# Fetched rows of the last edge column by way of a staging buffer, with a destination that depends on the loop turn, in a five-layer graph network

## The chip, the cores and the metric

The kernel runs on 1 core of one Trainium2 chip. The metric is device time in microseconds, from one launch. Engine names: PE (TensorE), DVE (VectorE), ACT (ScalarE), POOL (GpSimd), SP (SyncE, which only issues transfers and handles registers and semaphores). A name with a q behind it (SPq) is the engine's own instruction sequencer.

## The reference

Five graph layers over 12,500 nodes and 412,500 edges (two directions of 200,000 drawn edges, and a loop at each node), sorted by target node; node rows have 64 numbers. In the four layers that matter here each edge fetches a row of its source node, weighs it and adds it to its target:

```python
# two relational attention layers (8 relations, 4 heads); a plain one has 1 and 1
xw = jnp.einsum('ni,rio->rno', x, W)
alpha = leaky_relu(qn[etype, dst] + kn[etype, src], 0.2)
ex = jnp.exp(alpha - segment_max(alpha, dst)[dst])
attn = ex / segment_sum(ex, dst)[dst]
agg = segment_sum(attn[:, :, None] * xw[etype, src].reshape(-1, H, hc // H), dst)
# fourth layer: rows weighed with a given number for each edge
node_repr = segment_sum(xw[etypes, src] * norm, dst)
# fifth layer: relu(h[dst] + edge_feats), summed by src, then a small network with a layer norm
```

## The kernel before

The layers are called CONV1, CONV2, GAT, RGCN and GINE. The first four build a table in HBM with one row for each node (and relation): 68 numbers in CONV1 and CONV2 (64 and 4 attention terms), 65 in GAT, 64 in RGCN. Then a loop goes over the edges. Each of the 128 partitions owns 3,224 edges in a row, cut into CH = 52 chunks of J = 62 columns, so a chunk has 62 x 128 edges. The loop runs 26 times, two chunks a turn; the chunk of number b in a turn uses slot b of the buffer G.

For each chunk and each layer of these four:

- GpSimd waits for `idx_ready` (the indices of the chunk stand in `idx`, and the slot is free) and gathers 61 of the 62 columns, each with one indirect DMA of 128 rows (L682). Its semaphore is `gathered`.
- SyncE fetches the last column (`ROWED = 1`) row by row, one DMA for each partition, 128 in all (L645). It has fetched the list of byte addresses of the chunk's rows from HBM into `row_list` (L633, for both chunks at the start of a loop turn), waits for the same `idx_ready` (L638) and for the list (L640), and then takes 32 addresses at a time into registers (L643), makes values of them (L644) and issues 32 DMAs, each straight to its place in the slot. Everything is written out: the body of one loop turn (L631) holds 256 such DMAs. Behind a chunk's rows SyncE issues one DMA that fills a part of `h_edge` with zeros for the last layer (L649).
- VectorE works through the chunk. In CONV1, CONV2 and GAT its L1991 is the first operation that reads G, behind waits for `gathered` and for two semaphores of SyncE's rows; L1952 writes the indices of the chunk after next and with them frees the slot (`idx_ready`). In RGCN L1895 reads G and L1899 frees the slot, and the rank work of that layer (L1808, L1860) stands between.
- ScalarE copies and stores the sums; TensorE works in GAT and RGCN.

An order between engines comes from semaphores alone; each engine runs its own instructions in the order of the program. The other SyncE lines that are spoken of: L565 and L568, the short loop that stores the tables, and L672, which stores the result in a loop of 7 turns, its source and its destination both at a place that depends on the turn.

Of the kernel before, what the change touches and what calls it, by code (L numbers as in the profile page):

```python
# [7 lines left out]
F32 = mybir.dt.float32  # L8
I32 = mybir.dt.int32
BF16 = mybir.dt.bfloat16  # L10
U8 = mybir.dt.uint8
# [4 lines left out]
P = 128  # L16
N = 12500
E = 412500
D = 64
REL = 8  # L20
HEADS = 4
NT = -(-N // P)
NP = NT * P
J = 62
CH = 52
# [19 lines left out]
CONV1, CONV2, GAT, RGCN, GINE = range(5)  # L45
# [19 lines left out]
PF = D // PIECES  # L65
ROWED = 1
RUN = 32
ROWS = 2 * P
ROW_GROUPS = [(P, P + 64), (P + 64, ROWS)]
ROW_KIND = {0: 0, 1: 0, 2: 1, 3: 2}  # L70
QUARTERS = 4
assert HI * LO == NP and NG % 2 == 0 and NQ == 2 * NG and GROUP == 2 * QUAD and FARTHER > NP
# [2 lines left out]
def row_in(l):  # L75
    return D + HEADS_OF[l]
# [10 lines left out]
class Steps:  # L87
# [6 lines left out]
    def done(self, instruction):  # L94
        instruction.then_inc(self.sem, 1)
        self.n += 1
        self.whole += 1
# [22 lines left out]
def build(nc, a, out):  # L120
    ctx = ExitStack()
    with ctx:
        ctx.enter_context(nc.allow_non_contiguous_dma(reason="a few columns of one number for each partition"))

        def sb(name, shape, dt=F32):
            return ctx.enter_context(nc.sbuf_tensor(name, shape, dt))

        def sem(name):
            return ctx.enter_context(nc.semaphore(name))
# [13 lines left out]
        h_edge = dram("h_edge", (EP, D))  # L143
        zeros_d = dram("zeros_d", (P, J * D))
# [3 lines left out]
        row_lists = dram("row_lists", (3 * CH, ROWS), I32)  # L148
# [20 lines left out]
        ones_b = sb("ones_b", [P, 1], BF16)  # L169
        prev_src = sb("prev_src", [P, 1])  # L170
        edge0 = sb("edge0", [P, 1])
        row_list = sb("row_list", [CH, ROWS], I32)
        iota_r = sb("iota_r", [P, REL])
        idx = sb("idx", [P, 2, J], I32)
        w_raw = sb("w_raw", [P, REL, D])
# [159 lines left out]
        low_in = [sem(f"low_in{k}") for k in range(2)]  # L335
        lists_ready = sem("lists_ready")
        lists_out = sem("lists_out")
        list_in = [sem(f"list_in{b}") for b in range(2)]
        rows_in = [[sem(f"rows_in{b}_{k}") for k in range(len(ROW_GROUPS))] for b in range(2)]
        dst_ready = sem("dst_ready")  # L340
        cnt_ready = sem("cnt_ready")
        cnt_out = sem("cnt_out")
# [23 lines left out]
        idx_ready = sem("idx_ready")  # L366
        gathered = {l: [sem(f"gathered{l}_{b}") for b in range(2)] for l in SUMMED}
        chunk_begun = sem("chunk_begun")
# [27 lines left out]
        big_zero = sem("big_zero")  # L396
# [90 lines left out]
        def slots(l):  # L487
            h = HEADS_OF[l]
            ri, ro = row_in(l), row_out(l)
            G = cut(0, 2, J1, ri)  # L490
            O = cut(at_o, J, ro)
            return h, G, O
# [16 lines left out]
        lists = wide[0:CH].rearrange("p a b -> p (a b)").bitcast(I32)  # L509
        list_src, list_type = lists[:, 0:ROWS], lists[:, ROWS:2 * ROWS]  # L510

        def row_place(l, b, k):
            j, p = divmod(k, P)
            return slots(l)[1][p:p + 1, b, J - 1 + j, :].bitcast(U8)

        def row_bytes(l, at):
            n = 4 * row_in(l)
            return tables[l].bitcast(U8).rearrange("n f -> (n f)")[bass.ds(at, n)].unsqueeze(0)

        def gathered_columns(l):  # L520
            return J - ROWED

        def row_group(k):
            return [lo <= k < hi for lo, hi in ROW_GROUPS].index(True)

        block = ctx.enter_context(nc.Block())

# [2 lines left out]
        def _(sp):  # L530
            part = lambda x: x.rearrange("(p j) -> p j", p=P)
# [18 lines left out]
            indices = [sp.alloc_register(f"row{k}") for k in range(RUN)]  # L550
# [2 lines left out]
            sp.dma_start(dst_f.rearrange("(p s) k -> p (s k)", p=P), dst_v).then_inc(idx_dram, 16)  # L553
            sp.dma_start(sub_last, sub_v).then_inc(idx_dram, 16)
            sp.wait_ge(lists_ready, 1)
            sp.dma_start(row_lists[0:CH, :], row_list[:, :]).then_inc(lists_out, 16)
            sp.dma_start(row_lists[CH:2 * CH, :], list_src).then_inc(lists_out, 16)
            sp.dma_start(row_lists[2 * CH:3 * CH, :], list_type).then_inc(lists_out, 16)
            for l in LAYERS:
                if l in TABLED:  # L560

                    w = REL_OF[l] * row_in(l)
# [13 lines left out]
                    if l in SOFT:  # L576

                        sp.wait_ge(free_a, NT * (l + 1) + 2)
                        k = q_cols(l)
# [12 lines left out]
                if l == GINE:  # L592
# [5 lines left out]
                    w = J * D  # L598
                    he = h_edge.rearrange("(p j) k -> p (j k)", p=P)
# [16 lines left out]
                h, G, O = slots(l)  # L616
                if h:
                    k = q_cols(l)
                    w = J * k
# [7 lines left out]
                    sp.wait_ge(stored[q], 16 * TURNS * (l + 1))  # L627
                if l == CONV1:
                    sp.wait_ge(lists_out, 48)
                mine = (P, ROWS)  # L630
                with sp.Fori(0, CH // 2) as i:  # L631
                    for b in range(2):
                        sp.dma_start(row_list[b:b + 1, mine[0]:mine[1]],  # L633
                                     row_lists[bass.ds(i * 2 + (CH * ROW_KIND[l] + b), 1),
                                               mine[0]:mine[1]]).then_inc(list_in[b], 16)
                    for b in range(2):
                        sp.wait_ge(idx_ready, i * 2 + ((CH + 2) * l + b + 1))
                        sp.sem_inc(chunk_begun, 1)  # L638
                        sp.wait_ge(list_in[b], i * 16 + 16 * (CH // 2 * l + 1))
                        sp.sem_inc(chunk_begun, 1)  # L640
                        for k0 in range(mine[0], mine[1], RUN):
                            n = min(RUN, mine[1] - k0)
                            sp.load(indices[0:n], row_list[b:b + 1, k0:k0 + n])  # L643
                            for k, row in enumerate([sp.snap(r) for r in indices[0:n]]):  # L644
                                sp.dma_start(row_place(l, b, k0 + k),  # L645
                                             row_bytes(l, row)).then_inc(rows_in[b][row_group(k0 + k)], 16)
                        he = h_edge.rearrange("(p j) k -> p (j k)", p=P)
                        w = J * D // QUARTERS
                        sp.dma_start(he[:, bass.ds(i * (2 * J * D) + (b * J * D + l * w), w)], zeros_d[:, 0:w]).then_inc(big_zero, 16)  # L649

            for b in range(2):
                sp.wait_ge(scat[b], 16 * J * (CH // 2))
# [5 lines left out]
            w = J * (D + 1)  # L658
# [636 lines left out]
        def _(dve):  # L1295
            s = Steps(dve, v)
            done, settle = s.done, s.settle
# [63 lines left out]
            dve.wait_ge(loaded, 16 * 9)  # L1361
            done(stt(out=list_type, in0=list_src, scalar=float(REL), in1=list_type, op0=ALU.mult, op1=ALU.add))
            settle()
            done(ts_(row_list[:, :], list_type, 4.0 * row_in(CONV1), None, ALU.mult))
            done(ts_(list_src, list_src, 4.0 * row_in(GAT), None, ALU.mult))
            settle()
            ts_(list_type, list_type, 4.0 * row_in(RGCN), None, ALU.mult).then_inc(lists_ready, 1)
# [336 lines left out]
            for l in LAYERS:  # L1704
                h, G, O = slots(l)
# [49 lines left out]
                    dve.wait_ge(qi_in, 16 * (l + 1))  # L1755
                which = src8 if rels > 1 else src1
                nth = l
                if l:
                    for b in range(2):
                        for part in range(len(ROW_GROUPS)):  # L1760
                            dve.sem_clear(rows_in[b][part])
                if l == RGCN:
                    dve.sem_inc(ew_free, 1)
                for b in range(2):
# [112 lines left out]
                def weighted_sums(i, b, at, ranks):  # L1877

                    done(dve.tensor_copy(EWP[:, 1:J1], cut(at_q, EPP)[:, bass.ds(at, J)]))
                    dve.wait_ge(r_scan, i * 8 + 4 * b + 4)  # L1880
                    done(dve.tensor_copy(G[:, b, 0, 0:D], OT[:, 0:D, J]))
                    if ranks:
                        spread(at + 2 * J, b)
                    settle()

                    def piece_step(m):
                        q = m // 2
                        if m % 2 == 0:
                            if q == 0:
                                dve.wait_ge(gathered[l][b], i * (16 * gathered_columns(l)) + 16 * gathered_columns(l))  # L1890
                                for part, (lo, hi) in enumerate(ROW_GROUPS):
                                    dve.wait_ge(rows_in[b][part], i * (16 * (hi - lo)) + 16 * (hi - lo))
                            elif not ranks:
                                dve.wait_ge(r_scan, i * 8 + (4 * b + q + 4))
                            done(tt(WG[0].rearrange("p (f j) -> p f j", f=PF), G[:, b, :, piece(q)].rearrange("p j f -> p f j"),  # L1895
                                    bc(EWP, 1, PF), ALU.mult))
                            if q == PIECES - 1:
                                settle()
                                dve.tensor_copy(idx[:, b, :], which[:, bass.ds(at + 2 * J, J)]).then_inc(idx_ready, 1)  # L1899
                        else:  # L1900
                            settle()
                            dve.wait_ge(r_rep, i * 8 + (4 * b + q + 1))
                            dve.tensor_tensor_scan(OT[:, piece(q), :].rearrange("p f j -> p (f j)"),
                                                   REP[:, piece(q), :].rearrange("p f j -> p (f j)"), WG[0], 0.0,
                                                   ALU.mult, ALU.add).then_inc(r_scan, 1)

                    for m in range(NG):
                        if ranks:
                            rank_group(i + b if b else i, 1 - b, m, lambda: piece_step(m))
                        else:  # L1910
                            piece_step(m)
                    if ranks:
                        settle()
                        done(tt(src8[:, bass.ds(at + J, J)], RANK, rel[:, bass.ds(at + J, J)], ALU.add))
# [19 lines left out]
                with s.loop(CH // 2, 2 * per) as i:  # L1934
                    for b in range(2):
# [18 lines left out]
                        if h:  # L1954
# [30 lines left out]
                                spread(at + J, ob)  # L1985
                                dve.tensor_copy(first_f[:, ob, :], src1[:, bass.ds(at + J, J)]).then_inc(hl_ready, 1)
                            dve.wait_ge(gathered[l][b], i * (16 * gathered_columns(l)) + 16 * gathered_columns(l))
                            for part, (lo, hi) in enumerate(ROW_GROUPS):
                                dve.wait_ge(rows_in[b][part], i * (16 * (hi - lo)) + 16 * (hi - lo))

                            done(tt(Qs, qv, G[:, b, 1:J1, D:ri].rearrange("p j h -> p h j"), ALU.add))  # L1991
                            settle()
# [91 lines left out]
```

## Time and profile before

| what | us |
|---|---|
| median of 3 runs (33,578.2 to 33,600.14) | 33,599.65 |
| the profiled execution's own time | 33,607.79 |
| its span, first to last instruction | 33,606.1 |
| busy: POOL / DVE / PE / ACT | 16,518 / 10,616 / 5,884 / 5,430 |
| HBM traffic over the span | 58 GB/s |

No engine is busy for half of the span, and the transfers use a small share of the DMA engines, so the time is in what waits for what. SyncE's work (registers, branches, issuing) is not counted as busy; it is read from the instructions of its lines. A profile line of a source line gives engine, operation, tiles, count, then the shortest, median and longest duration in ns, then the start of the first and the last of them in us.

### The profile page before, as it was taken

How to read it: one execution, taken by the hardware profiler on the slowest of the kernel's cores; microseconds unless marked ns; L12 is line 12 of the kernel's file. 1: busy time of each engine (PE TensorE's matmuls, PEld its weight loads, DVE VectorE, ACT ScalarE, POOL GpSimd, SP SyncE). 2: the span in 40 equal slices, each digit the busy share in tenths (PEclk: the TensorE clock that was granted, in tenths of full speed). 3: DMA queues.
4: the chain of work that ended last, by engine and by line, in shares of the span. 5: the costliest groups of instructions: out<-in, count | busy, mean ns of one | idle time of the engine just before them, and what ended most of it. 6: DMA issues, size and time to landing. Idle time of an engine off the chain costs nothing.

```text
span 33606.1 us, 176459 instructions
## 1 busy us (share of the span) xinstructions
PE 5884.3 (18%) x30665; PEld 4129.7 (12%) x30665; DVE 10616.4 (32%) x9483; ACT 5430.2 (16%) x4707; POOL 16518.1 (49%) x17069
## 2 busy tenths in 40 slices
PE   2000000020000000122222223333333332232311
PEld 1000000010000000111111112333333320000001
DVE  2222222212222222233333333444444441011136
ACT  1111111111111111111001111111111111111145
POOL 5444444444444444544444443444444447767652
PEclk9999999999999999755555555555555555555555
DMA  4111111121111111111111111111111111111134
GB/s 139 50 50 50 50 50 50 50 67 47 50 50 50 50 50 50 31 39 39 36 39 39 39 39 56 33 36 34 34 33 34 36 35 69 67 72 70 70 135 172
DMA packets 818099, 1838.52 MB, mean 55 GB/s; under 512 B 396681, under 2 KB 431205, under 8 KB 762825
## 3 DMA queue, kind: packets, MB, share of 16 engines
q0 software_dynamic: 544128, 569.36, 8.8%
q10 hardware_dynamic: 88736, 721.35, 5.5%
q1 hardware_dynamic: 184489, 541.60, 4.8%
q14 instruction: 733, 6.00, 0.1%
q8 instruction: 13, 0.21, 0.0%
HBM read 1007.48 MB, written 929.23 MB: 58 GB/s over the span
## 4 chain that ended last, share of the span: by engine, by line
another core or an unknown queue 30%; issue 29%; SPq 24%; DVE 10%; PE 5%; ACT 1%; DMA 1%; ACTq 0%; POOL 0%; DVEq 0%; POOLq 0%
SPq L645 19%; DVE region L1808 3%; SPq L643 2%; PE ps L1145 2%; DVE region L1871 1%; DVE ps L1943 1%; SPq L644 1%; DVE region L1946 1%; DVE region L1850 1%; DMA region<-by_src 1%; DVE region L1860 1%; PE ps L1201 1%; PE ps L1138 1%; ACT region L899 1%
## 5 line engine op out<-in xcount | busy, mean ns | idle before, releaser
L682 POOL DMA_INDIRECT region<-table,idx x12688 | 12000.0, 946 | 13887.4 <-DVE idx L1952 6900.2
L772 POOL DMA_INDIRECT by_src<-region,idx x3224 | 3240.5, 1005 | 1284.7 <-issue 1039.0
L1808 DVE TENSOR_TENSOR region<-ps,region 128x2048 bf16<-128x2048 f32 x833 | 1845.9, 2216 | 2222.7 <-remote 2077.1
L1991 DVE TENSOR_TENSOR region<-ps,region 128x248 f32<-128x248 f32 (+1 forms) x156 | 74.3, 476 | 7565.9 <-DMA region<-table 7565.9
L1249 PE MATMUL ps<-ident,region 128*68 128x128 f32 (+1 forms) x3 | 1.3, 442 | 12623.2 <-DVE region L2054 12623.2
L1145 PE MATMUL ps<-region 98*128 98x128 f32 x6448 | 1661.5, 438 | 916.3 <-issue 634.9
L1860 DVE TENSOR_TENSOR region<-region,ps 98x512 f32<-98x512 f32 x832 | 553.1, 665 | 3704.3 <-remote 3059.3
L899 ACT COPY region<-region 128x4216 f32<-128x4216 f32 (+1 forms) x156 | 1182.3, 7579 | 2458.5 <-DVE region L2037 1765.2
L1145 PEld LDWEIGHTS ps<-region 98*128 98x128 f32 x6448 | 1454.4, 330 | 1014.4 <-issue 754.0
L1249 PEld LDWEIGHTS ps<-ident,region 128*68 128x68 f32 (+1 forms) x3 | 0.4, 150 | 12623.9 <-DVE region L2054 12623.9
L1575 DVE TENSOR_TENSOR_SCAN region<-region,ps 128x1008 f32<-128x1008 f32 x208 | 451.7, 2234 | 3403.4 <-ACT ps L1013 3264.0
L938 ACT ACTIVATE region<-ps 128x248 f32<-128x248 f32 (+1 forms) x156 | 50.5, 324 | 9123.6 <-DVE ps L2005 9123.6
L1240 PE MATMUL ps<-region,ident 128*128 128x512 f32 (+1 forms) x832 | 849.0, 1110 | 3408.6 <-issue 2124.3
L977 ACT COPY region<-ps 98x512 f32<-98x512 f32 x832 | 476.2, 572 | 5798.0 <-remote 3295.3
L1946 DVE TENSOR_TENSOR_SCAN region<-region,ps 128x1008 f32<-128x1008 f32 x624 | 1382.8, 2244 | 10.7
L1943 DVE TENSOR_TENSOR ps<-region,ps 128x1008 f32<-128x1008 f32 x624 | 1192.0, 1941 | 105.2 <-ACT ps L939 96.2
L1138 PE MATMUL ps<-region 128*98 128x128 bf16 x3224 | 540.7, 320 | 3637.9 <-DVE region L1860 3075.6
L1957 DVE TENSOR_TENSOR_SCAN region<-region,ps 128x2016 f32<-128x2016 f32 x104 | 452.8, 4354 | 1580.4 <-ACT region L933 1200.4
L936 ACT ACTIVATE region<-ps 128x4032 f32<-128x4032 f32 x52 | 183.7, 3532 | 4734.2 <-DVE ps L2005 4734.2
L1098 PE MATMUL ps<-later,ident_b 128*128 128x512 bf16 x832 | 413.8, 497 | 2963.6 <-issue 1505.0
L1850 DVE TENSOR_TENSOR region<-ps,region 128x1024 bf16<-128x1024 f32 (+1 forms) x416 | 493.1, 1185 | 1287.5 <-remote 1007.5
L1020 ACT ACTIVATE region<-ps 128x512 f32<-128x512 f32 (+1 forms) x416 | 243.4, 585 | 3669.0 <-remote 2505.3
(294 smaller groups left out, 16273.3 us busy)
## 6 DMA issues: line engine op xcount, KB each, us to landing
sums<-region ACTq DMA_DIRECT2D x104, 2232.0 KB
region<-table SPq DMA_DIRECT2D x13312, 0.3 KB
sums<-region ACTq DMA_DIRECT2D x104, 1984.0 KB, 11.1
region<-table,idx POOLq DMA_INDIRECT x12688
region<-table SPq DMA_DIRECT2D x6656, 0.3 KB
region<-table SPq DMA_DIRECT2D x6656, 0.2 KB
sums<-region ACTq DMA_DIRECT2D x52, 2046.0 KB
region<-by_src SPq DMA_DIRECT2D x52, 2015.0 KB, 9.6
```

The source lines that it names most:

```text
L645: sp.dma_start(row_place(l, b, k0 + k), row_bytes(l, row)).then_inc(rows_in[b][row_group(k0 + k)], 16)
L682: pool.indirect_dma_start(out=to, out_offset=None, in_=table, in_offset=bass.IndirectOffsetOnAxis(ap=index, axis=0)).then_inc(s, 16)
L772: pool.indirect_dma_start(out=by_src, out_offset=bass.IndirectOffsetOnAxis(ap=idx[:, b, j:j + 1], axis=0), in_=MSG[:, b, j, :], in_offset= ...
L899: last = act.copy(O[:, :, 0:D + h], OT[:, 0:D + h, 1:J1].rearrange("p f j -> p j f"))
L1138: pe.matmul(ps[0:HI, 1, (j % QUAD) * LO:(j % QUAD + 1) * LO], HOT[RGCN][:, m % 2, j % GROUP, 0, 0:HI], HOT[RGCN][:, m % 2, j % GROUP, 1, : ...
L1145: last = pe.matmul(ps[:, 6 + n % 2, c * LO:(c + 1) * LO], AT[0:HI, n % 2, c * LO:(c + 1) * LO], BASE[0:HI, c, :], start=True, stop=True)
L1240: pe.matmul(o, ident[:, :], XS[:, :, 1 + j0:1 + j1].rearrange("p f j -> p j f"), start=True, stop=False)
L1808: tt(HOT[l][:, m % 2, 0:n], it, bc(HALF[l][1][b][:, js[0]:js[0] + n, :], 3, LO), ALU.is_equal).then_inc(ab_ready, 1)
L1850: tt(same_b[:, m % 2, 0:n, :], ps[:, 6:8, :].rearrange("p a (c i) -> p (a c) i", i=P)[:, 0:n, :], bc(first_f[:, b, js[0]:js[0] + n], 2, P) ...
L1860: tt(flat[0:HI, 0:w], flat[0:HI, 0:w], ps[0:HI, 1, 0:w], ALU.add).then_inc(h_add, 1)
L1943: return tt(wg[q % 2].rearrange("p (f j) -> p f j", f=PF), rows, bc(weight[q], 1, PF), ALU.mult)
L1946: return dve.tensor_tensor_scan(OT[:, piece(q), :].rearrange("p f j -> p (f j)"), REP[:, piece(q), :].rearrange("p f j -> p (f j)"), wg[q ...
```

## The change

SyncE's rows no longer go to the slot. They go to a staging buffer, `column`, of 32 partitions: row k of turn `part` lies in partition k at column `part * row_in`. The 128 rows of a chunk are issued in a loop of 4 turns of 32, inside a loop over the two chunks, so the destination of a row DMA depends on a loop register. The list of a chunk is fetched for that chunk alone, and the fill of `h_edge` is issued behind it. Then SyncE waits for all 128 rows, then for `idx_ready`, then it issues four DMAs that move 32 rows each from the staging buffer into the slot, and waits until these have landed. VectorE waits for the moves (`column_in`) in place of the rows. SyncE clears the semaphore of the rows itself at the start of a layer.

```diff
+PARTS = P // RUN
+AWAY = 64
-        row_list = sb("row_list", [CH, ROWS], I32)
+        row_list = sb("row_list", [P, PARTS * (D + HEADS)], I32)
+        column = row_list[0:RUN].bitcast(F32)
+        row_now = row_list[AWAY:AWAY + 1, 0:P]
-        def row_place(l, b, k):
-            j, p = divmod(k, P)
-            return slots(l)[1][p:p + 1, b, J - 1 + j, :].bitcast(U8)
+        def row_place(l, k, part):
+            return column[k:k + 1, bass.ds(part * row_in(l), row_in(l))].bitcast(U8)
...
                 with sp.Fori(0, CH // 2) as i:
-                    for b in range(2):
-                        sp.dma_start(row_list[b:b + 1, mine[0]:mine[1]],
-                                     row_lists[bass.ds(i * 2 + (CH * ROW_KIND[l] + b), 1),
-                                               mine[0]:mine[1]]).then_inc(list_in[b], 16)
-                    for b in range(2):
-                        sp.wait_ge(idx_ready, i * 2 + ((CH + 2) * l + b + 1))
+                    with sp.Fori(0, 2) as b:
+                        sp.dma_start(row_now,
+                                     row_lists[bass.ds(i * 2 + b + CH * ROW_KIND[l], 1), P:ROWS]).then_inc(list_in, 16)
+                        sp.dma_start(he[:, bass.ds(i * (2 * J * D) + (b * (J * D) + l * w), w)], zeros_d[:, 0:w]).then_inc(big_zero, 16)
+                        sp.wait_ge(list_in, i * 32 + (b * 16 + 16 * (CH * l + 1)))
                         sp.sem_inc(chunk_begun, 1)
-                        sp.wait_ge(list_in[b], i * 16 + 16 * (CH // 2 * l + 1))
+                        with sp.Fori(0, PARTS) as part:
+                            sp.load(indices, row_now[:, bass.ds(part * RUN, RUN)])
+                            for k, row in enumerate([sp.snap(r) for r in indices]):
+                                sp.dma_start(row_place(l, k, part), row_bytes(l, row)).then_inc(rows_in, 16)
+                        sp.wait_ge(rows_in, i * (32 * P) + (b * (16 * P) + 16 * P))
                         sp.sem_inc(chunk_begun, 1)
-                        for k0 in range(mine[0], mine[1], RUN):
-                            n = min(RUN, mine[1] - k0)
-                            sp.load(indices[0:n], row_list[b:b + 1, k0:k0 + n])
-                            for k, row in enumerate([sp.snap(r) for r in indices[0:n]]):
-                                sp.dma_start(row_place(l, b, k0 + k),
-                                             row_bytes(l, row)).then_inc(rows_in[b][row_group(k0 + k)], 16)
-                        sp.dma_start(he[:, bass.ds(i * (2 * J * D) + (b * J * D + l * w), w)], zeros_d[:, 0:w]).then_inc(big_zero, 16)
+                        sp.wait_ge(idx_ready, i * 2 + (b + ((CH + 2) * l + 1)))
+                        sp.sem_inc(chunk_begun, 1)
+                        for part in range(PARTS):
+                            sp.dma_start(G[part * RUN:(part + 1) * RUN, bass.ds(b, 1), J, :],
+                                         column[:, part * ri:(part + 1) * ri].unsqueeze(1)).then_inc(column_in, 16)
+                        sp.wait_ge(column_in, i * (32 * PARTS) + (b * (16 * PARTS) + 16 * PARTS * (CH * l + 1)))
+                        sp.sem_inc(chunk_begun, 1)
...
-                            for part, (lo, hi) in enumerate(ROW_GROUPS):
-                                dve.wait_ge(rows_in[b][part], i * (16 * (hi - lo)) + 16 * (hi - lo))
+                            dve.wait_ge(column_in, i * (32 * PARTS) + 16 * PARTS * (CH * l + b + 1))
```

## Rows read from the trace of the kernel before

**Rows 1.** The page, part 4: the chain that ended last, shares by line.

```profile
SPq L645 19%; DVE region L1808 3%; SPq L643 2%; PE ps L1145 2%; DVE region L1871 1%; DVE ps L1943 1%; SPq L644 1%; DVE region L1946 1%; DVE region L1850 1%; DMA region<-by_src 1%; DVE region L1860 1%; PE ps L1201 1%; PE ps L1138 1%; ACT region L899 1%
```

**Rows 2.** Waits, CONV1's loop (562 to 6860): us in total, times, longest.

```profile
DVE region L1991 <- DMA region<-table: 3753.0, 52, 167.0
```

**Rows 3.** Timeline of VectorE: start, duration, operation, idle before and its releaser.

```profile
3040.29 0.58 DVE L1991 TENSOR_TENSOR region<-ps,region 128x248 f32<-128x248 f32 x1 [69.77 <-DMA region<-table]
...
3163.47 0.59 DVE L1991 TENSOR_TENSOR region<-ps,region 128x248 f32<-128x248 f32 x1 [73.44 <-DMA region<-table]
```

**Rows 4.** Line L682, GpSimd's gathers, 3057 to 3134 and 3180 to 3258.

```profile
L682 POOL DMA_INDIRECT region<-table,idx x61: 942/947/962, 3057.8 to 3132.8; - x61
...
L682 POOL DMA_INDIRECT region<-table,idx x61: 942/947/948, 3181.0 to 3256.0; - x61
```

**Rows 5.** Line L645, 3049 to 3059.3 and 3152 to 3162.5: outside a burst.

```profile
L645 SPq DMA_DIRECT2D region<-table x32: 217/218/277, 3049.4 to 3059.1; - x32
...
L645 SPq DMA_DIRECT2D region<-table x32: 217/218/258, 3152.1 to 3162.2; - x32
```

**Rows 6.** Line L631, the loop's branch: middle 24 turns of CONV1, CONV2, GAT, RGCN.

```profile
L631 SPq COMPARE_BRANCH  x24: 54/54/54, 1113.3 to 6649.8; - x24
...
L631 SPq COMPARE_BRANCH  x24: 54/54/54, 7765.1 to 13315.0; - x24
...
L631 SPq COMPARE_BRANCH  x24: 13/54/708, 14417.5 to 20016.5; - x24
...
L631 SPq COMPARE_BRANCH  x24: 54/54/54, 21152.3 to 27367.2; - x24
```

**Rows 7.** Lines L645, L643, L644, 3060 to 3143; last, L644 from 3100 to 3132.

```profile
L645 SPq MOVE region<-table x44: 1/688/709, 3062.2 to 3141.8; - x44
L645 SPq DMA_DIRECT2D region<-table x44: 1/688/1397, 3062.3 to 3142.5; - x44
...
L643 SPq TENSOR_LOAD <-row_list x2: 700/1414/2127, 3059.3 to 3108.2; - x2
...
L644 SPq FUSED_REGOPS  x8: 37/434/700, 3061.5 to 3113.8; - x8
...
L644 SPq FUSED_REGOPS  x4: 691/696/700, 3109.6 to 3113.8; - x4
```

**Rows 8.** Lines L643 and L644, 3149 to 3153: the head of 32 rows.

```profile
L643 SPq TENSOR_LOAD <-row_list x1: 2124/2124/2124, 3149.1 to 3149.1; - x1
...
L644 SPq FUSED_REGOPS  x4: 37/176/176, 3151.3 to 3151.9; - x4
```

**Rows 9.** Line L631 at 3035 to 3050, and L565, a short loop, 225 to 300.

```profile
L631 SPq ALU_OP  x1: 37/37/37, 3040.0 to 3040.0; - x1
...
L631 SPq FUSED_REGOPS  x1: 68/68/68, 3044.0 to 3044.0; - x1
...
L565 SPq COMPARE_BRANCH  x3: 50/152/163, 232.8 to 291.7; - x3
L565 SPq FUSED_REGOPS  x3: 38/50/55, 233.0 to 291.9; - x3
```

**Rows 10.** Lines L633 (lists issued) and L640 (first list there), 3035 to 3050.

```profile
L633 SPq DMA_DIRECT2D row_list<-row_lists x2: 218/230/241, 3044.2 to 3044.6; - x2
...
L640 SPq EVENT_SEMAPHORE  x1: 17/17/17, 3046.4 to 3046.4; - x1
```

**Rows 11.** SyncE's own waits over the span: us in total, times, longest.

```profile
SPq L638 <- DVE idx L1899: 525.1, 50, 13.9
```

**Rows 12.** Line L672, the store with both places from the loop register.

```profile
L672 SPq FUSED_REGOPS  x7: 55/55/65, 33425.1 to 33603.0; - x7
L672 SPq MOVE out<-X x7: 29/29/29, 33425.2 to 33603.1; - x7
L672 SPq DMA_DIRECT2D out<-X x7: 338/339/365, 33425.3 to 33603.2; - x7
```

**Rows 13.** The page, part 3: queue that brings instructions: packets, MB, share.

```profile
q14 instruction: 733, 6.00, 0.1%
```

More of the change, by code:

```diff
@@ L67 @@
 RUN = 32
+PARTS = P // RUN
+AWAY = 64
 ROWS = 2 * P
-ROW_GROUPS = [(P, P + 64), (P + 64, ROWS)]
 ROW_KIND = {0: 0, 1: 0, 2: 1, 3: 2}
@@ L337, in build @@
         lists_out = sem("lists_out")
-        list_in = [sem(f"list_in{b}") for b in range(2)]
-        rows_in = [[sem(f"rows_in{b}_{k}") for k in range(len(ROW_GROUPS))] for b in range(2)]
+        list_in = sem("list_in")
+        rows_in = sem("rows_in")
+        column_in = sem("column_in")
         dst_ready = sem("dst_ready")
@@ L521, in gathered_columns @@
             return J - ROWED
-        def row_group(k):
-            return [lo <= k < hi for lo, hi in ROW_GROUPS].index(True)
         block = ctx.enter_context(nc.Block())
@@ L555, in _ @@
             sp.wait_ge(lists_ready, 1)
-            sp.dma_start(row_lists[0:CH, :], row_list[:, :]).then_inc(lists_out, 16)
+            sp.dma_start(row_lists[0:CH, :], row_list[0:CH, 0:ROWS]).then_inc(lists_out, 16)
             sp.dma_start(row_lists[CH:2 * CH, :], list_src).then_inc(lists_out, 16)
@@ L629, in _ @@
                     sp.wait_ge(lists_out, 48)
-                mine = (P, ROWS)
-                with sp.Fori(0, CH // 2) as i:
-                    for b in range(2):
-                        sp.dma_start(row_list[b:b + 1, mine[0]:mine[1]],
-                                     row_lists[bass.ds(i * 2 + (CH * ROW_KIND[l] + b), 1),
-                                               mine[0]:mine[1]]).then_inc(list_in[b], 16)
-                    for b in range(2):
-                        sp.wait_ge(idx_ready, i * 2 + ((CH + 2) * l + b + 1))
-                        sp.sem_inc(chunk_begun, 1)
-                        sp.wait_ge(list_in[b], i * 16 + 16 * (CH // 2 * l + 1))
-                        sp.sem_inc(chunk_begun, 1)
-                        for k0 in range(mine[0], mine[1], RUN):
-                            n = min(RUN, mine[1] - k0)
-                            sp.load(indices[0:n], row_list[b:b + 1, k0:k0 + n])
-                            for k, row in enumerate([sp.snap(r) for r in indices[0:n]]):
-                                sp.dma_start(row_place(l, b, k0 + k),
-                                             row_bytes(l, row)).then_inc(rows_in[b][row_group(k0 + k)], 16)
-                        he = h_edge.rearrange("(p j) k -> p (j k)", p=P)
-                        w = J * D // QUARTERS
-                        sp.dma_start(he[:, bass.ds(i * (2 * J * D) + (b * J * D + l * w), w)], zeros_d[:, 0:w]).then_inc(big_zero, 16)
@@ new lines, in _ @@
+                he = h_edge.rearrange("(p j) k -> p (j k)", p=P)
+                w = J * D // QUARTERS
+                ri = row_in(l)
+                if l:
+                    sp.sem_clear(rows_in)
+                with sp.Fori(0, CH // 2) as i:
+                    with sp.Fori(0, 2) as b:
[3 more added lines that the diff above has]
+                        sp.wait_ge(list_in, i * 32 + (b * 16 + 16 * (CH * l + 1)))
+                        sp.sem_inc(chunk_begun, 1)
+                        with sp.Fori(0, PARTS) as part:
[3 more added lines that the diff above has]
+                        sp.wait_ge(rows_in, i * (32 * P) + (b * (16 * P) + 16 * P))
+                        sp.sem_inc(chunk_begun, 1)
+                        sp.wait_ge(idx_ready, i * 2 + (b + ((CH + 2) * l + 1)))
[5 more added lines that the diff above has]
+                        sp.sem_inc(chunk_begun, 1)
@@ L1363, in _ @@
             settle()
-            done(ts_(row_list[:, :], list_type, 4.0 * row_in(CONV1), None, ALU.mult))
+            done(ts_(row_list[0:CH, 0:ROWS], list_type, 4.0 * row_in(CONV1), None, ALU.mult))
             done(ts_(list_src, list_src, 4.0 * row_in(GAT), None, ALU.mult))
@@ L1757, in _ @@
                 nth = l
[L1758 to L1761, printed above, removed]
                 if l == RGCN:
@@ L1987, in _ @@
                             dve.wait_ge(gathered[l][b], i * (16 * gathered_columns(l)) + 16 * gathered_columns(l))
-                            for part, (lo, hi) in enumerate(ROW_GROUPS):
-                                dve.wait_ge(rows_in[b][part], i * (16 * (hi - lo)) + 16 * (hi - lo))
+                            dve.wait_ge(column_in, i * (32 * PARTS) + 16 * PARTS * (CH * l + b + 1))
                             done(tt(Qs, qv, G[:, b, 1:J1, D:ri].rearrange("p j h -> p h j"), ALU.add))
```

## The prediction

> **What bounds the kernel now.** I read the chain of work first: the largest line in it that names an instruction is L645, SyncE's row loads [rows 1]. Then the waits of the first loop over edges: VectorE's L1991, the first operation of a chunk that reads the fetched rows, waits for `region<-table` in 52 of 52 chunks, 3,753 us in all [rows 2]. Both GpSimd's column gathers and SyncE's rows are such transfers, so the timelines decide. VectorE starts a chunk at 3040.29 and the next at 3163.47 [rows 3]; GpSimd's 61 gathers between them started from 3057.8 to 3132.8, 0.95 us each, and the next burst began at 3181.0 [rows 4]; SyncE issued its last row at 3162.2 [rows 5], 1.3 us ahead of VectorE's start. So SyncE's column is the last to arrive, by 28 us. One turn of the loop (two chunks) takes 240.7, 241.3, 243.4 and 270.2 us in the four layers (first and last branch over 23 turns), thus 120.4, 120.7, 121.7 and 135.1 us a chunk [rows 6].
>
> Why does a column of 128 rows take 120 us? Outside GpSimd's bursts 32 rows go out in 10 us: 0.313 and 0.326 us a row, two instructions each, a MOVE and the DMA of 218 ns [rows 5]. Inside a burst nearly every SyncE instruction takes 0.7 us and its successor starts another 0.7 us later, MOVE and register work as well as DMAs: four register operations in a row start 1.4 us apart [rows 7]. From 3060 to 3143, when the last slow ones end, SyncE gets through 44 + 44 + 2 + 8 = 98 instructions in 83 us, that is 44 rows and two turn heads. The price in a burst is therefore a price per instruction, not per row or byte. That is the key to this change. What causes it no row says; I use it as it stands.
>
> The rest closes the cycle. A head of 32 rows is a register load of 2.1 us and four register operations of 0.57 us in all [rows 8], with four gaps of some 0.04 us 2.9 us. From the end of a loop turn to the end of the wait for the new lists go 6.4 us per two chunks [rows 9, 10], 3.2 a chunk; the fill of h_edge is one DMA with a computed place, 0.5 us by the price of a move below. Sum for a chunk of before: 83 + 84 rows x 0.32 = 26.9 + 2 heads x 2.9 = 5.8 + 3.2 + 0.5 = 119.4, against 120.4 measured: the sum misses 1.0 us.
>
> **The change part by part.**
> *The early start* (rows no longer wait for a free slot) removes next to nothing where SyncE is the bound. SyncE's only long waits for the slot are in RGCN: 525 us in 50 chunks [rows 11]. Gain in the other layers: none.
>
> *The rolled loop.* The body of a turn of two chunks, with 256 rows written out, ends in a jump after which the next instruction starts 3.9 us later; a short SyncE loop jumps in 0.2 us [rows 9]. The new body holds 32 rows, so I take 0.2 us for each of its four jumps a chunk. The Trainium skill (Runtime: NRT & Kernel Launch, section Instruction fetch mechanics) says that a taken branch to code outside the few pages that are held must wait for a fetch. By that rule, with which the two jumps agree, the new loops gain as long as they stay in those pages; if they do not, it is the second rival.
>
> *The place that depends on the turn.* Before, only the source of a row depended on a register. Now the destination does too, and each row lies in another partition, so each needs its own sum. The trace has one DMA whose two sides both come from a loop register, the result's store L672: a FUSED_REGOPS of 55 ns, a MOVE of 29, the DMA of 339 [rows 12]. So I expect three instructions a row, not two. Outside a burst the third costs from 0.07 us (a one-step register operation of 37 ns [rows 9] and a gap of 0.033, half of what 0.313 leaves beside 0.218 and 0.029) to 0.095 (55 ns and the gap of 0.04 in a row of 0.326); I take 0.07, as the product can be shared and one addition is left: 0.39 us a row. Nothing below zero: an instruction is added. In a burst it costs as much as any other: 98 instructions less one head of 8 (load, four register operations, jump and index) give 90 / 3 = 30 rows in 83 us instead of 44.
>
> *The staging buffer is single.* A chunk's rows can only go out when the moves of the chunk before have landed. Added to SyncE's cycle: the list for every chunk, in the open, from its issue 2.2 us [rows 10] and 0.4 us ahead of it (jump, place); the fill of h_edge is issued beneath that wait. Then the landing of the last row, 1.3 us [rows 5, 3]. Then four moves: three issues of 0.055 + 0.029 + 0.339 and three gaps of 0.04 = 0.54 us each, 1.6; the fourth from issue to landing between 1.3 (the row) and 2.2 (the list), say 1.8. Two more waits and semaphore steps: 0.2. Queued behind these waits on SyncE are the next chunk's list and rows; VectorE waits for the moves. The Trainium skill (DMA: Bandwidth & Descriptors, section Anatomy of one DMA) states a fixed 2 us or so for a DMA, mostly until the write is confirmed; it speaks against a second hop. By it the two hops would cost an estimated 4.0 us instead of 3.1, which over 50 chunks of four layers makes some 180 us more, 36,490; the row landing measured here is shorter, and the sum goes by the rows.
>
> *Sum for a chunk after:* 83 + 98 rows x 0.39 = 38.2 + 3 heads outside x 3.1 = 9.3 + 2.6 + 1.3 + 3.4 + 0.2 = 138.0 us. SyncE is busy all the time, so this holds wherever the burst falls in its cycle; a layer takes the longer of it and its own cycle. Per chunk: CONV1 +17.6, CONV2 +17.3, GAT +16.3, RGCN +2.9 (its 135.1 us are bound elsewhere, and SyncE's slack there, 525 / 50 = 10.5 us, is used up); together 54.1. Some 50 of 52 chunks of a layer have a burst beside them: 50 x 54.1 = 2,705 us. The profiled execution took 33,607.8 us (span 33,606.1), 8 us over the median of 33,599.65; 33,607.8 + 2,705 = 36,313, or about **36,300 us** beside the median.
>
> Its own range: with 0.383 us a row and 1.3 us for the moves' landing a chunk takes 136.8, and with RGCN untouched the sum is +2,380: 35,980. With 0.42 a row and 2.2 it is 141.4: +3,390, 36,990.
>
> What I cost at nothing: the DMA traffic (128 rows a chunk once more, inside the chip); GpSimd, whose burst needs only the slot and the indices; VectorE, whose three waits become two. The covers that go are named: the lists were fetched once for two chunks and are now alone on the path.
>
> **The rivals.**
> *The third instruction is not there* (a shared place, or all sums packed ahead of the rows). Then 90 / 2 = 45 rows pass in a burst and 83 x 0.32 = 26.6 remain: 126.4 us a chunk, +6.0, +5.7, +4.7, 0, sum 820: 34,420. For it: the register copies of a turn are packed, eight and more to an instruction, four for 32 rows [rows 8]. Against: L672, and additions stand between the DMAs.
>
> *The new loops refetch code at each jump:* 3.9 - 0.2 = 3.7 us x 4 = 14.8 more, 152.8 us, 113 x 50 = 5,665: 39,270. Against it the short loop [rows 9].
>
> *Faster: the slow steps come from SyncE's long written-out body,* whose code arrives in 733 packets, 7 for each of 104 turns [rows 13]; a body that stays in place would then run at 0.39 us a row also in a burst. SyncE would need 128 x 0.39 + 4 x 3.1 + 7.5 = 70 us and hide behind GpSimd: a CONV chunk would be 17.5 (VectorE's start to the burst, 3163.47 to 3181.0) + 76 + 1.3 = 94.8 us, 25.6 and 25.9 less; the other two layers keep their own cycles. 50 x 51.5 = 2,570 less: 31,040. It decides from the point where a chunk falls under 120.4 us: 17.6 us less outside the bursts is 45 rows or 135 instructions more inside one, 233 in 83 us, one in 0.36 us instead of 0.85. Against it: with one packet for about 37 rows, a lack of code would show as a few long stops, not as the same 0.7 us on every instruction; a register load of 2.1 us takes 0.7 in the burst [rows 7], so its own work is not what is slow; and the same body is fast outside the burst.
>
> *No change* would need SyncE off the path without a faster burst; nothing in the rows supports it.
>
> **How the numbers follow.** Forecast 0.70; no third instruction 0.12; refetch 0.06; faster 0.09; no change 0.03. A measurement of this kernel can tell about 0.2% from no change. Slower 0.88, same 0.03, faster 0.09. The range takes in the forecast's own 35,980 to 36,990 and the first rival (34,420) with some room: 34,000 to 37,200; refetch and faster are left out.
>
> **What the changed profile would show.** Right: three SyncE instructions a row; some 30 rows in a burst at the old step of 0.7 us; rows 0.38 to 0.42 us apart outside it; branches of about 138 us a chunk in all four layers; VectorE waiting for the move where it waited for the rows. The sum falls if rows in a burst come faster than one in 2.5 us, if there are two instructions a row, if code packets rise instead of vanishing, or if RGCN grows as much as CONV1, which would mean that its other bound is coupled to SyncE.

## The result, and the profile after

| what | us |
|---|---|
| before, median of 8 runs | 33,590.12 (33,560.01 to 33,615.02) |
| after, median of 8 runs | 45,588.64 (45,545.03 to 45,608.64) |
| ratio | 1.3571, 95% interval 1.3556 to 1.3585 |
| span of the profiled execution of after | 45,581.6 |

The change makes the kernel slower by 36%. The prediction had slower, but 36,300 us in a range of 34,000 to 37,200: 9,300 us are missing from its sum. Line numbers of after: L645 is still the row's DMA, L643 and L644 the head of 32 rows, L635 the loop, L637 the list, L641, L647 and L654 the waits for the list, the rows and the moves, L651 the moves; L1990 is VectorE's first reader (L1991 before) and L687 GpSimd's gather.

The page of after, part 3 (queue: packets, MB, share of 16 engines) and part 4 (shares of the chain). [rows 1, 13] answer to it.

```profile
q1 hardware_dynamic: 983209, 550.23, 4.4%
...
q14 instruction: 44, 0.36, 0.0%
...
SPq 57%; issue 31%; another core or an unknown queue 7%; DMA 2%; PE 1%; DVE 1%; ACT 1%; POOL 0%; ACTq 0%; DVEq 0%; POOLq 0%
SPq L645 49%; SPq L643 4%; SPq L644 2%; SPq L651 1%; DMA row_list<-table 1%; DMA region<-row_list 1%; SPq L642 1%; DMA region<-by_src 1%; PE ps L1206 1%; PE ps L1208 0%; SPq L639 0%; DVE region L1609 0%; SPq L604 0%; ACT region L1038 0%
```

L645 holds 49% of the chain where it held 19%. Code is hardly fetched any more: 44 packets for 733. SyncE's queue q1 carries 983,209 packets with the same number of row DMAs.

The loop's branch L635 in the middle of CONV1, CONV2, GAT and RGCN, as in [rows 6]: duration in ns (shortest, median, longest), first and last start.

```profile
L635 SPq COMPARE_BRANCH  x24: 50/50/50, 1322.5 to 9220.1; - x24
L635 SPq COMPARE_BRANCH  x24: 50/50/50, 10646.4 to 18642.7; - x24
L635 SPq COMPARE_BRANCH  x24: 50/50/50, 20172.3 to 29657.9; - x24
L635 SPq COMPARE_BRANCH  x24: 50/50/50, 31126.3 to 39347.6; - x24
```

First to last branch over 23 turns of two chunks: 171.7, 173.8, 206.2 and 178.7 us a chunk, where 138.0 stood in the prediction for every layer. Two things are to be explained: 34 to 41 us in CONV1, CONV2 and RGCN, and 68 in GAT.

VectorE's timeline at L1990 (start, duration, then the idle time before it and its releaser), to be laid beside [rows 3]:

```profile
3038.69 0.58 DVE L1990 TENSOR_TENSOR region<-ps,region 128x248 f32<-128x248 f32 x1 [122.27 <-DMA region<-row_list]
3210.61 0.59 DVE L1990 TENSOR_TENSOR region<-ps,region 128x248 f32<-128x248 f32 x1 [122.16 <-DMA region<-row_list]
```

VectorE waits for the moves out of the staging buffer (`region<-row_list`), 122 us of every 172. Line L645 outside a burst in CONV1 (3145 to 3165) and in GAT (25028 to 25045), to be laid beside [rows 5]:

```profile
L645 SPq DMA_DIRECT2D row_list<-table x25: 528/529/529, 3144.5 to 3164.8; - x25
L645 SPq MOVE row_list<-table x24: 29/29/29, 3145.2 to 3164.7; - x24
L645 SPq FUSED_REGOPS  x23: 46/46/51, 3145.1 to 3164.6; - x23
...
L645 SPq DMA_DIRECT2D row_list<-table x18: 771/777/780, 25028.0 to 25044.6; - x18
```

Here is the missing time. The third instruction is there, and costs 46 ns, as priced. But the DMA beside it now takes 529 ns to issue, and 777 in GAT, where it took 218. A row is (3164.8 - 3144.5) / 24 = 0.85 us over this stretch with its turn head, and 0.72 us between neighbours (46 + 29 + 529 ns and three gaps of some 0.04). The trace's record of one such DMA shows why it is another operation than before: its destination is 16 elements of 17 bytes, in GAT 13 of 20, in RGCN 16 of 16. Before, it was one element of 272, 260 or 256 bytes. q1 has 798,720 packets more than before (184,489 there, in the same part of the page): two for each added piece, 2 x (19,968 rows x 15 + 6,656 x 12) = 758,784, and 39,936 others, which the kernel with whole rows below has too.

The Trainium skill (DMA: Bandwidth & Descriptors, section "Why a DMA increments its semaphore by 16 and not by 1") says that software can split a contiguous one-dimensional pattern by the largest factor up to 16, so that it spreads over the DMA engines. The trace agrees: 272 = 16 x 17, 260 = 13 x 20. The rows of before, with the same lengths and a fixed place, were left whole.

Inside a burst, 3064 to 3134 (GpSimd's gathers start from 3056.2 to 3131.3):

```profile
L645 SPq MOVE row_list<-table x19: 2/699/784, 3064.0 to 3130.1; - x19
L645 SPq DMA_DIRECT2D row_list<-table x19: 4/700/752, 3064.1 to 3131.5; - x19
L645 SPq FUSED_REGOPS  x18: 3/690/710, 3064.6 to 3132.9; - x18
```

The slow step of [rows 7] is still there, 0.7 us on every instruction, register work too. Last, the staging buffer: L647, L651, L654 and L641 at 3000 to 3050.

```profile
L647 SPq EVENT_SEMAPHORE  x1: 17/17/17, 3034.4 to 3034.4; - x1
...
L651 SPq DMA_DIRECT2D region<-row_list x4: 550/572/611, 3034.8 to 3036.9; - x4
...
DMA to landing us min/median/max: 1.7/1.8/1.8
...
L654 SPq EVENT_SEMAPHORE  x1: 17/17/17, 3038.7 to 3038.7; - x1
...
L641 SPq EVENT_SEMAPHORE  x1: 17/17/17, 3041.2 to 3041.2; - x1
```

The last row's DMA starts at 3032.5; the wait for the rows ends at 3034.4, the four moves land by 3038.7, the next list is there at 3041.2. From the end of the last row's issue (3033.05) to the next register load (3041.4) go 8.4 us; the prediction's terms for this (2.6 + 1.3 + 3.4 + 0.2) make 7.5.

### The profile page after: what moved, and what is told of

Same layout as the page of the kernel before. It is cut to its first block, busy times and chain, and to the rows that moved or that the text cites. A ratio compares the mean times of both kernels' runs of the same rounds, so it can differ in the third digit from the quotient of the medians.

```text
span 45581.6 us, 208093 instructions
## 1 busy us (share of the span) xinstructions
PE 5906.9 (13%) x30665; PEld 4151.0 (9%) x30665; DVE 10617.3 (23%) x9483; ACT 5431.5 (12%) x4707; POOL 16553.7 (36%) x17069
## 3 DMA queue, kind: packets, MB, share of 16 engines
q1 hardware_dynamic: 983209, 550.23, 4.4%
## 4 chain that ended last, share of the span: by engine, by line
SPq 57%; issue 31%; another core or an unknown queue 7%; DMA 2%; PE 1%; DVE 1%; ACT 1%; POOL 0%; ACTq 0%; DVEq 0%; POOLq 0%
SPq L645 49%; SPq L643 4%; SPq L644 2%; SPq L651 1%; DMA row_list<-table 1%; DMA region<-row_list 1%; SPq L642 1%; DMA region<-by_src 1%; PE ps L1206 1%; PE ps L1208 0%; SPq L639 0%; DVE region L1609 0%; SPq L604 0%; ACT region L1038 0%
## 5 line engine op out<-in xcount | busy, mean ns | idle before, releaser
L687 POOL DMA_INDIRECT region<-table,idx x12688 | 11999.8, 946 | 25389.7 <-DVE idx L1952 16232.7
L1990 DVE TENSOR_TENSOR region<-ps,region 128x248 f32<-128x248 f32 (+1 forms) x156 | 74.4, 477 | 17181.9 <-DMA region<-row_list 17181.9
L1895 DVE TENSOR_TENSOR ps<-region,ps 128x1008 f32<-128x1008 f32 x208 | 385.4, 1853 | 4212.2 <-DMA region<-row_list 4212.1
L1943 DVE TENSOR_TENSOR ps<-region,ps 128x1008 f32<-128x1008 f32 x624 | 1192.1, 1941 | 105.2 <-ACT ps L944 96.3
L1143 PEld LDWEIGHTS ps<-region 128*98 128x98 bf16 x3224 | 365.5, 191 | 5984.8 <-DVE region L1861 5399.3
```

What stands on the lines that cost most here:

```text
L687: pool.indirect_dma_start(out=to, out_offset=None, in_=table, in_offset=bass.IndirectOffsetOnAxis(ap=index, axis=0)).then_inc(s, 16)
L1143: pe.matmul(ps[0:HI, 1, (j % QUAD) * LO:(j % QUAD + 1) * LO], HOT[RGCN][:, m % 2, j % GROUP, 0, 0:HI], HOT[RGCN][:, m % 2, j % GROUP, 1, : ...
L1943: return tt(wg[q % 2].rearrange("p (f j) -> p f j", f=PF), rows, bc(weight[q], 1, PF), ALU.mult)
```

## The experiments

The theory (A): the cut of the row makes its issue dear. Rivals: any DMA with both places from registers is dear (B); the two hops and waits cost more than priced (C); and, for the steps inside a burst, that they have nothing to do with GpSimd's gathers (T2).

**Whole rows, place still from a register.**

```diff
+PRIME = {272: 271, 260: 257, 256: 251}
-            return column[k:k + 1, bass.ds(part * row_in(l), row_in(l))].bitcast(U8)
+            n = 4 * row_in(l)
+            return column[k:k + 1, bass.ds(part * row_in(l), row_in(l))].bitcast(U8)[:, 0:PRIME[n]]
-            return tables[l].bitcast(U8).rearrange("n f -> (n f)")[bass.ds(at, n)].unsqueeze(0)
+            return tables[l].bitcast(U8).rearrange("n f -> (n f)")[bass.ds(at, PRIME[n])].unsqueeze(0)
```

> The changed kernel with 271, 257 and 251 bytes of each row in place of 272, 260 and 256 (the last few bytes of a row are not fetched): lengths that have no divisor, so that a row stays one piece, with its place still from a register and three instructions a row. Theory A (the split in 16 pieces makes the issue of a row dear): the DMA of L645 falls from 529 ns to between 218 and 339 (the store L672 of before, whose two places both come from a register), a row outside a burst to 0.39 to 0.5 us, a CONV1 chunk from 171.7 to 138 to 146 us, the time to 36,300 to 37,900. Rival B (a DMA with both places from registers is dear by itself, in one piece too): 529 ns stays, 171 us a chunk, 45,500.

Measured: 37,147.9 us, ratio to before 1.1058 (1.1039 to 1.1076). The row DMA is L647 here. First outside a burst (2990 to 3016) in CONV1, then the branches L637 of the four layers:

```profile
L647 SPq MOVE row_list<-table x38: 29/29/38, 2990.0 to 3015.9; - x38
L647 SPq DMA_DIRECT2D row_list<-table x38: 227/227/268, 2990.1 to 3015.9; - x38
L647 SPq FUSED_REGOPS  x36: 46/46/61, 2990.4 to 3015.8; - x36
```

```profile
L637 SPq COMPARE_BRANCH  x25: 50/50/50, 909.8 to 7605.9; - x25
L637 SPq COMPARE_BRANCH  x25: 50/50/50, 8559.4 to 15331.9; - x25
L637 SPq COMPARE_BRANCH  x25: 50/50/50, 16266.5 to 23078.6; - x25
L637 SPq COMPARE_BRANCH  x25: 50/50/50, 23986.1 to 30991.4; - x25
```

One to five bytes fewer in a row, and its issue falls from 529 to 227 ns. (In the three kernels that leave bytes out, VectorE also fills a corner of `row_list` with zeros once, ahead of the layers.) Over 24 turns a chunk takes 139.5, 141.1, 141.9 and 145.9 us. B falls: a place from a register is hardly dearer by itself, 227 ns for 218. This kernel is the one that the prediction had priced.

**The turns written out: whole rows, fixed place, staging kept.**

```diff
-                        with sp.Fori(0, PARTS) as part:
+                        for part in range(PARTS):
```

> The changed kernel with its four turns of 32 rows written out, so that a row's place in the staging buffer is fixed; the staging buffer, the two hops and all waits stay. Theory A: two instructions a row, one piece, 218 ns; 42 rows in a burst as before; a CONV1 chunk near 126 us, 34,400 if RGCN stays at 135 us a chunk. Rival C (the two hops and the waits cost more than the 10 us a chunk that the sum gave them): over 130 us a chunk, over 35,300. If the longer body (some 300 instructions a turn) is fetched again at its jump, 3.7 us a chunk more, 35,100.

Measured: 34,411.7 us, ratio 1.0243 (1.0226 to 1.026). L645 outside a burst (3020 to 3052), then the branches L635.

```profile
L645 SPq MOVE row_list<-table x57: 29/29/38, 3020.0 to 3051.8; - x57
L645 SPq DMA_DIRECT2D row_list<-table x57: 217/218/288, 3020.1 to 3051.8; - x57
```

```profile
L635 SPq COMPARE_BRANCH  x24: 45/45/45, 1138.4 to 6959.3; - x24
L635 SPq COMPARE_BRANCH  x24: 45/45/45, 7855.5 to 13674.3; - x24
L635 SPq COMPARE_BRANCH  x24: 45/45/45, 14799.2 to 20563.5; - x24
L635 SPq COMPARE_BRANCH  x24: 3/12/1386, 21847.1 to 28048.6; - x24
```

Two instructions a row, 126.5, 126.5, 125.3 and 134.8 us a chunk: what the prediction's first rival gave (126.4 in the first three, 34,420 in all). So the staging buffer with its two hops costs some 6 us a chunk in CONV1 and CONV2, 3.6 in GAT and nothing in RGCN, and C falls.

**The price by the number of pieces.**

```diff
+BYTES_OF = {0: 262, 1: 268, 2: 248, 3: 247}
-            return column[k:k + 1, bass.ds(part * row_in(l), row_in(l))].bitcast(U8)
+            return column[k:k + 1, bass.ds(part * row_in(l), row_in(l))].bitcast(U8)[:, 0:BYTES_OF[l]]
```

> The changed kernel with 262, 268, 248 and 247 bytes of each row in CONV1, CONV2, GAT and RGCN (the rest of a row is not fetched), which are cut in 2, 4, 8 and 13 pieces. Theory A1 (a price for each piece, 218 ns at one and 529 at 16, so 21 ns a piece): L645's DMA takes 239, 280, 363 and 467 ns. Rival A2 (any split at all leaves a short way, and the number of pieces hardly matters): about 500 to 530 ns for 2, 4 and 8 pieces, and the 777 ns of GAT's 13 pieces for 13.

Measured: 48,139 us (one run). Line L645 over the loops of CONV1 (2 pieces), CONV2 (4), GAT (8), RGCN (13):

```profile
L645 SPq DMA_DIRECT2D row_list<-table x6655: 1/597/1622, 553.5 to 10227.6; - x196
...
L645 SPq DMA_DIRECT2D row_list<-table x6655: 1/612/1660, 10626.3 to 20488.6; - x196
...
L645 SPq DMA_DIRECT2D row_list<-table x6656: 2/659/1386, 20858.7 to 31094.5; - x196
...
L645 SPq DMA_DIRECT2D row_list<-table x6656: 2/777/1400, 31451.9 to 42197.9; - x196
```

The price is not one by the piece (A1): the first cut adds 370 ns, six further pieces 62, five more 118, and 16 pieces are cheaper than 2. It is the cut, more than its size, as A2 had it, though at 597 to 659 where it had 500 to 530. GAT's extra time is its 13 pieces: RGCN's row takes the same 777 ns once it is cut in 13.

**The cut at a fixed place.** Turns written out, and:

```diff
+CUT = {0: 17, 1: 17, 2: 20, 3: 16}
-            return column[k:k + 1, bass.ds(part * row_in(l), row_in(l))].bitcast(U8)
+            c = CUT[l]
+            return column[k:k + 1, bass.ds(part * row_in(l), row_in(l))].bitcast(U8).rearrange(
+                "o (a c) -> o a c", c=c)[:, :, 0:c - 1]
```

(and the same of the source).

> The turns written out as in e2, so that the place in the staging buffer is fixed, but each row cut by hand into 16 pieces (13 in GAT) that leave out one byte of 17 (of 20, of 16). Theory A (the cut makes the issue dear, wherever the place comes from): two instructions a row, the DMA near 500 ns (GAT 750), rows outside a burst 0.6 us apart, CONV chunks near 153 us, GAT near 173, 40,500 in all. Rival B2 (it takes both, a cut row and a place from a register): the DMA stays near 220 ns and the time near 34,400.

Measured: 42,058.9 us, ratio 1.2513 (1.2492 to 1.2533). L650 over the loops of CONV1 and GAT, then the branches L640 of CONV1 and GAT.

```profile
L650 SPq DMA_DIRECT2D row_list<-table x6656: 1/538/1494, 551.9 to 8885.8; - x196
...
L650 SPq DMA_DIRECT2D row_list<-table x6656: 3/738/1396, 17988.8 to 27388.9; - x196
```

```profile
L640 SPq COMPARE_BRANCH  x24: 45/45/45, 930.7 to 8307.1; - x24
...
L640 SPq COMPARE_BRANCH  x24: 45/45/45, 18403.7 to 26723.6; - x24
```

The cut alone makes the issue dear (538 and 738 ns), with two instructions and a fixed place: 160.4 us a chunk in CONV1, 180.9 in GAT. B2 falls. It was expected at 153 and 173: outside a burst neighbouring rows start 0.63 us apart where 0.6 was taken, and the cut costs something in a burst too, which the estimate had left out. Rows issued in 70 us of a burst, from 8 us behind its first gather, counted from the DMA records of the row's line and averaged over CONV1's chunks (the first and last two left out): 31.2 before, 32.5 with fixed whole rows, 26.6 with fixed cut ones, 23.2 with whole rows at a place from a register, 19.1 after.

**The slow steps.** Fewer gathers behind the first turn of a layer:

```diff
+LATER = 1
-                        for j in range(gathered_columns(l)):
+                        for j in range(LATER):
```

> The changed kernel in which GpSimd gathers its 61 columns only in the first turn of a layer and one column in each later chunk (60 columns of the slot keep old rows). Theory T1 (SyncE's 0.7 us steps come from GpSimd's gathers): no slow steps are left; a CONV chunk is 128 rows x 0.72 + 21 us for heads, list, landing and moves = 113 us, GAT 128 x 0.974 + 21 = 146, RGCN between 113 and its own 135: 33,300 to 34,400 in all. Rival T2 (the slow steps come from other work that falls in the same stretch, VectorE's or ScalarE's or the stores of sums): rows 4.2 us apart remain, over 165 us a chunk, over 45,000.

> The same with 30 columns in each later chunk. T1 with a price by the gather: 30 gathers are in flight for about half of the stretch, so a CONV chunk lies halfway between 113 and 172 us, near 143, and the whole near 39,800. If a few gathers are enough for all of the slow stretch: near 172 and 45,500; if only a long queue of them does it: near 113.

Measured: 33,570 us with one gather and 38,406 with 30 (one run each). With one gather, L646 (the row's line) over most of a chunk, 3000 to 3110, with its gather at 3083.5; then CONV1's branches L636 with one gather.

```profile
L646 SPq DMA_DIRECT2D row_list<-table x124: 528/529/1229, 2999.9 to 3109.8; - x124
L646 SPq MOVE row_list<-table x123: 29/29/38, 3000.6 to 3109.7; - x123
L646 SPq FUSED_REGOPS  x119: 46/46/66, 3000.5 to 3109.6; - x119
```

```profile
L636 SPq COMPARE_BRANCH  x25: 50/50/50, 906.5 to 6361.3; - x25
```

And with 30:

```profile
L636 SPq COMPARE_BRANCH  x25: 50/50/50, 926.8 to 7409.4; - x25
```

In this stretch the register instructions between the rows take 66 ns at most, and those of the heads 68 to 186 ns, as outside a burst. CONV1's chunk takes 113.6, 135.1 and 171.7 us with 1, 30 and 61 gathers. T2 falls: the slow steps come with the gathers and grow with their number, somewhat less than by the gather at 30 (143 had been expected). Why a gather slows SyncE's instructions stays open.

**Without SyncE's rows.** From the kernel before: `ROWED = 0`, so that GpSimd gathers all 62 columns.

```diff
-ROWED = 1
+ROWED = 0
...
-                        for k0 in range(mine[0], mine[1], RUN):
-                            n = min(RUN, mine[1] - k0)
-                            sp.load(indices[0:n], row_list[b:b + 1, k0:k0 + n])
...
-                                for part, (lo, hi) in enumerate(ROW_GROUPS):
-                                    dve.wait_ge(rows_in[b][part], i * (16 * (hi - lo)) + 16 * (hi - lo))
```

> The kernel before with all 62 columns gathered by GpSimd and no rows fetched by SyncE (ROWED = 0; the lists and their waits go, the fill of h_edge stays). If SyncE's column is what bounds the kernel before, a CONV chunk takes between 78 us (GpSimd's 62 gathers at 1.23 us one behind the other) and 95 (its burst only begins 17.5 us after VectorE's start), and the time falls to between 27,200 (GAT as fast too, RGCN at its 135 us) and 31,000 (GAT and RGCN as before). If something else takes over at once, it stays above 33,000.

Measured: 29,760.7 us, ratio 0.8857 (0.8843 to 0.8872). The page, part 4, by line; then VectorE's first reader, L1975 here, from 1000 to 5000 (CONV1).

```profile
POOL region L670 22%; DVE region L1796 3%; PE ps L1133 2%; DVE region L1859 2%; DVE ps L1929 1%; DVE region L1932 1%; POOL by_src L760 1%; DMA region<-by_src 1%; DVE region L1848 1%; DVE region L1838 1%; PE ps L1189 1%; ACT region L887 1%; PE ps L1126 1%; PE ps L1191 1%
```

```profile
L1975 DVE TENSOR_TENSOR region<-ps,region x46: 583/587/591, 1050.1 to 4958.3; 128x248 f32<-128x248 f32 x46
its engine sat idle before it (us, times) until:
  DMA region<-table,idx: 1750.8, 46
```

A CONV1 chunk takes (4958.3 - 1050.1) / 45 = 86.8 us, and GpSimd's gather line is now the largest in the chain. The column that cost SyncE 120 us costs GpSimd one more gather. This version beats both kernels, and it shows that the reading of the bound was right: with SyncE's column gone, the time falls by 11%.

## Why the prediction was wrong

Four of the kernels make a ladder (us a chunk from the branches, as above; time in us, before as measured beside the two kernels below it):

| rows go to | row | CONV1 | CONV2 | GAT | RGCN | time |
|---|---|---|---|---|---|---|
| the slot (before) | whole | 120.4 | 120.7 | 121.7 | 135.1 | 33,603 |
| staging, fixed place | whole | 126.5 | 126.5 | 125.3 | 134.8 | 34,412 |
| staging, place from a register | whole | 139.5 | 141.1 | 141.9 | 145.9 | 37,148 |
| staging, place from a register (after) | cut | 171.7 | 173.8 | 206.2 | 178.7 | 45,589 |

- **The bound** was right: SyncE's column, shown by the version without it.
- **The early start** was right at nothing: RGCN, the only layer with long waits for the slot, goes from 135.1 to 134.8 with it.
- **The rolled loop** was right: 44 packets of code for 733. The rivals that hung on code fall with it, the fetch at each jump and the faster one, since the body now stays in place and the slow steps are as slow as before; they belong to the gathers.
- **The staging buffer** was right in size: 6.1 us a chunk in CONV1 (126.5 against the rival's 126.4). That the two agree to 0.1 us is partly luck: written out, a chunk's code ends in a jump after which SyncE's next instruction starts 2.7 us later (L636, 3035.4 to 3038.0), which the rival's sum did not have. From the start of its issue the last row lands in 1.2 us when it is whole (3029.9 to 3031.1, same kernel) and in 1.9 when it is cut, where 1.3 was taken; the moves land in 1.8, as taken, but are issued 0.7 us apart and not 0.54. The section of the Trainium skill that the prediction cites for 2 us is on transfers that GpSimd issues; these are SyncE's, and its row came in under that figure whole or cut.
- **The place that depends on the turn** is the step that failed, and within it one term: "0.39 us a row". The third instruction was priced rightly (46 ns against 37 to 55); the DMA beside it was carried over at its old 218 ns, though its destination had changed its form. Cut in 16, it takes 529 ns, and the row 0.72 us, where a whole one with its place from a register takes 0.42. With the sum's 98 rows outside a burst that is 98 x 0.30 = 29.4 us a chunk, and the four rows fewer that pass in a burst add 4 x 0.72 = 2.9; the ladder's last step in CONV1 is 32.2. In GAT, at 777 ns, it is 64.3. With whole rows the prediction's sum comes near, 139.5 measured in CONV1 for 138.0, but with some luck: at the 0.42 us that a row took, the upper end that was kept for it, the sum gives 140.9, so two small misses partly cancel.
- **The bounds** were too narrow for the same reason: both ends were drawn for the instruction that is added and the landing of the moves, none for the instruction that changes. L672's DMA, 339 ns with both places from registers [rows 12], stood in the working for the row's number of instructions and as the price of a move. As the price of the row's DMA it would have given 138.0 + 98 x 0.12 = 150 us a chunk and a range that reaches beyond 37,200, still short of 529; and a whole row with both places from registers took 227.
- **All layers alike** missed by less, but it missed: with whole rows RGCN takes 145.9 us where 138.0 was forecast, 10.8 more than before and not 2.9. The rows had a hint of it: 135.1 less 10.5 of waits [rows 6, 11] is 124.6 us of SyncE's own, 4 above CONV1's, and the forecast's 17.6 on top make 142.2. With one gather a chunk RGCN takes (27401.6 - 21911.7) / 48 = 114.4, beside CONV1's 113.6 (its branches L636, first and last of 25), so the difference comes with the bursts. By the count above, with whole rows at a place from a register, 18 rows pass in RGCN and 16 in GAT where 23 pass in CONV1; at 0.42 us a row that is 2 to 3 us. The rest of RGCN's difference no run tells apart.

```profile
L636 SPq COMPARE_BRANCH  x25: 50/50/50, 21911.7 to 27401.6; - x25
```

Could the cut have been read ahead of the run? Not its price: no row of before has a DMA that writes a cut row into one partition. That it might come could have been weighed: the rule of the Trainium skill cited above speaks of just such a pattern, [1, N], and by it 272, 260 and 256 bytes can all be split; the rows of before, whole at the same lengths, spoke against it.

## What to carry to other kernels

When an edit makes an address depend on a register, compare the element counts and sizes of the DMA before and after, not only the number of instructions around it: the same bytes can become another operation with another issue time. Where an engine that issues many small DMAs is the bound, the issue time is the kernel's time, so bound it for the changed form too, and not only for what is added. And ask first whether that engine should do the work at all: here a column of 128 rows took SyncE 120 us and GpSimd about one and a half.

## What the runs showed of the hardware

- SyncE's issue time for one row of 247 to 272 bytes into one partition, place from a register: 227 to 234 ns whole (medians of a layer's loop), 597, 612, 659 and 777 in 2, 4, 8 and 13 pieces, 529 in 16. At a fixed place: 218 to 225 whole, 538 in 16, 738 in 13.
- SyncE's instructions, register work among them, take 0.7 us each while GpSimd's gathers are under way; with one gather a chunk those between the rows took 66 ns at most in a stretch of 110 us.
- GpSimd's gathers start 1.25 us apart in a burst of 61 ((3131.3 - 3056.2) / 60) and 1.40 us apart on average (86.8 / 62) when chunks follow one another without a pause.
